# A graph network's propagation hops: scaling and residual in one VectorE step instead of a ScalarE and a VectorE step

**Trace summary.** How to read it: one execution, slowest core, us unless ns; L and a number is a source line. 1 busy time by engine, 2 the same in 40 slices (tenths; PEclk the granted TensorE clock), 3 DMA queues, 4 the chain that set the end, 5 groups by cost and what they waited for, 6 DMA issues and landing times. The chain is left out here.

```text
span 4856.5 us, 58028 instructions
## 1 busy us (share of the span) xinstructions
PE 3204.0 (66%) x14040; PEld 1875.4 (39%) x14040; DVE 3210.1 (66%) x11234; ACT 2646.9 (55%) x5675; POOL 2587.9 (53%) x2478
## 2 busy tenths in 40 slices
PE   5663003555664899997788599996777777777740
PEld 1121001333332555565445344444444444444420
DVE  6663403667675777787888854547778777777760
ACT  0221001222335887866668566657888877888830
POOL 0334774332216446685677232307666777776776
PEclk9555556778876999998789799998889888898865
DMA  3001101222224654453224233314333433433331
GB/s 124 0 0 59 55 1 55 93 87 82 86 95 161 199 158 155 153 170 93 66 63 143 75 119 95 100 60 126 120 120 120 123 123 122 121 122 120 109 93 40
DMA packets 295365, 486.13 MB, mean 100 GB/s; under 512 B 71794, under 2 KB 108771, under 8 KB 294558
## 3 DMA queue, kind: packets, MB, share of 16 engines
q1 hardware_dynamic: 222686, 369.66, 22.2%
q0 software_dynamic: 72384, 113.22, 9.3%
HBM read 257.89 MB, written 226.00 MB: 100 GB/s over the span
## 5 line engine op out<-in xcount | busy, mean ns | idle before, releaser
L2434 POOL DMA_INDIRECT hop_V<-hop_table,g_row x980 | 1023.2, 1044 | 421.6 <-issue 307.7
L326 PE MATMUL src_ps<-w_ident,src_xn 128*128 128x128 f32 x300 | 71.6, 399 | 564.0 <-DVE src_xn L475 563.9
L2495 DVE TENSOR_TENSOR_SCAN hop_agg<-g_follows,hop_agg,hop_ps 128x512 f32<-128x512 uint8 x250 | 319.4, 1278 | 175.7 <-PE hop_ps L2457 174.5
L1664 POOL DMA_INDIRECT layer_V<-table,g_row x294 | 300.8, 1023 | 233.8 <-DMA table<-layer_em 147.2
L413 ACT ACTIVATE src_hT<-src_ps 128x512 f32<-128x512 f32 x75 | 44.8, 598 | 677.0 <-PE src_ps L326 676.4
L1968 POOL DMA_INDIRECT gcn_V<-table,g_row x294 | 304.5, 1036 | 127.6 <-issue 86.0
L2483 ACT ACTIVATE hop_rows<-hop_ps,g_mix 128x128 f32<-128x128 f32 x1000 | 283.9, 369 | 152.4 <-PE hop_ps L2457 151.5
L308 POOL TENSOR_TENSOR src_rs<-src_ve,w_power 128x4 f32<-128x4 f32 x100 | 102.9, 1063 | 471.2 <-DVE src_ve L470 471.2
L2457 PE MATMUL hop_ps<-w_ident,hop_V 128*128 128x128 f32 x1000 | 185.6, 316 | 207.5 <-DMA hop_V<-hop_table,g_row 206.5
L326 PEld LDWEIGHTS src_ps<-w_ident,src_xn 128*128 128x128 f32 x300 | 48.9, 201 | 586.9 <-DVE src_xn L475 586.9
L677 POOL DMA_INDIRECT pairs<-sort_pair,sort_to x100 | 105.0, 1050 | 294.8 <-DVE sort_to L794 272.0
(11 more groups left out here) (527 smaller groups left out, 10146.6 us busy)
## 6 DMA issues: line engine op xcount, KB each, us to landing
hop_table<-hop_rows SPq DMA_DIRECT2D x225, 256.0 KB
table<-src_tap SPq DMA_DIRECT2D x125, 256.0 KB
layer_mean<-mean SPq DMA_DIRECT2D x100, 256.0 KB, 3.0
all_A_x<-in_x SPq DMA_DIRECT2D x98, 256.0 KB
all_B_x<-in_x SPq DMA_DIRECT2D x98, 256.0 KB
out<-all_E_o SPq DMA_DIRECT2D x98, 256.0 KB, 2.1
hop_table<-src_tap SPq DMA_DIRECT2D x75, 256.0 KB, 3.4
table<-layer_em SPq DMA_DIRECT2D x75, 256.0 KB, 2.7
```

Source lines behind the costliest of these rows:

```text
L326: ins = pe.transpose(ps[u][:, c], xn[u][:, c], w["ident"][:])
L1664: pool.indirect_dma_start(V[q % LV][:, t * D:(t + 1) * D], None, T[l], bass.IndirectOffsetOnAxis(g["row"][:, k:k + 1], 0), bounds_check=sl ...
L2434: pool.indirect_dma_start(V[q % HV][:, t * D:(t + 1) * D], None, table(p), bass.IndirectOffsetOnAxis(g["row"][:, k:k + 1], 0), bounds_chec ...
L2495: steps.mark("run", dve.tensor_tensor_scan(agg[q % HA][:], follows[:, span_of(q % NCH)], bank(q)[:], before, ALU.mult, ALU.add))
```

**Old kernel.**

- median of 3 runs: 4856.52 us
- profiled execution, its own time and span: 4858.25 us, 4856.5 us
- busy over the whole span: PE 66%, VectorE 66%, ScalarE 55%, GpSimd 53%
- hop passes: first gather starts, last gather starts: 3284.2 us, 4717.4 us
- GpSimd's gathers waiting for the stores of the hop before: 102.9 us, 8 times, the longest 21.2 us
- the one such wait put down to "issue": at most 12.9 us

**Computes.**

```python
h0 = h
for _ in range(K):                      # K = 10
    hs = h * norm
    msgs = hs[src]
    agg = segment_sum(msgs, dst)
    h = agg * norm * (1.0 - ALPHA) + h0 * ALPHA      # ALPHA = 0.1
x = x + h
```

**Patch.** VectorE reads the transposed sums from PSUM, multiplies by `mix` and adds `YT` in one `scalar_tensor_tensor` for each of the four tiles. ScalarE's step and its semaphore are gone; TensorE's wait for a free bank and the wait for a free row buffer move to VectorE's new step. The scheduler's graph is changed alike, so the static orders are worked out anew.

```diff
@@ -2368,11 +2368,10 @@
         made = [("store", (p - 1) * NCH + j) for j in range(NCH)] if c == 0 and p else []
         for t in tiles_in(c):
             g.add(f"gv{t}", q, "pool", 1.3, due - 10, [("tv", q - HV), *made], 2.5)
-        g.add("tv", q, "pe", 0.5, due, [(f"gv{tiles_in(c)[-1]}", q), ("sm", q - 4)])
+        g.add("tv", q, "pe", 0.5, due, [(f"gv{tiles_in(c)[-1]}", q), ("row", q - 4)])
         g.add("run", q, "dve", 1.27, due, [("tv", q), ("run", q - 1), ("tx", q - HA)])
         g.add("tx", q, "pe", 0.5, due, [("run", q)])
-        g.add("sm", q, "act", 1.65, due, [("tx", q), ("store", q - HR), ("o", q - HR)])
-        g.add("row", q, "dve", 0.69, due, [("sm", q)])
+        g.add("row", q, "dve", 1.15, due, [("tx", q), ("store", q - HR), ("o", q - HR)])
         if p < HOPS - 1:
             g.add("store", q, "sp", 0.06, due, [("row", q)], 2.6)
         else:
@@ -2459,7 +2458,7 @@
 
             def turn_rows(q):
                 pe.wait_ge(v_in[q % HV], arrived(q, HV))
-                wait(pe, "sm", q - 4)
+                wait(pe, "row", q - 4)
                 steps.mark("tv", turn(q, V[q % HV]))
 
             def turn_sums(q):
@@ -2470,20 +2469,7 @@
 
         @block.scalar
         def _(act):
-            def scaled(q):
-                c = q % NCH
-                wait(act, "tx", q)
-                p = q - HR
-                if p >= Q3:
-                    wait(act, "o", p)
-                elif p >= 0:
-                    act.wait_ge(row_out[p % HR], 16 * (p // HR + 1))
-                for t in range(TPC):
-                    e, k = slice(t * D, (t + 1) * D), c * TPC + t
-                    ins = act.activation(rows[q % HR][:, e], bank(q)[:, e], ACT.Identity, scale=g["mix"][:, k:k + 1])
-                steps.mark("sm", ins)
-
-            steps.run({"sm": scaled, **stream_scalar(act, stream)})
+            steps.run(stream_scalar(act, stream))
 
         @block.vector
         def _(dve):
@@ -2495,9 +2481,19 @@
                 steps.mark("run", dve.tensor_tensor_scan(agg[q % HA][:], follows[:, span_of(q % NCH)], bank(q)[:], before,
                                                          ALU.mult, ALU.add))
 
-            def add_tenth(q):
-                wait(dve, "sm", q)
-                steps.mark("row", dve.tensor_tensor(rows[q % HR][:], rows[q % HR][:], YT[:, span_of(q % NCH)], ALU.add))
+            def mixed(q):
+                c = q % NCH
+                wait(dve, "tx", q)
+                p = q - HR
+                if p >= Q3:
+                    wait(dve, "o", p)
+                elif p >= 0:
+                    dve.wait_ge(row_out[p % HR], 16 * (p // HR + 1))
+                for t in range(TPC):
+                    e, k = slice(t * D, (t + 1) * D), c * TPC + t
+                    ins = dve.scalar_tensor_tensor(out=rows[q % HR][:, e], in0=bank(q)[:, e], scalar=g["mix"][:, k:k + 1],
+                                                   in1=YT[:, span_of(c, t, D)], op0=ALU.mult, op1=ALU.add)
+                steps.mark("row", ins)
 
             def output(q):
                 c = q - Q3
@@ -2512,7 +2508,7 @@
 
             dve.memset(agg[HA - 1][:, CH - 1:CH], 0.0).then_inc(zeroed, 1)
             dve.wait_ge(zeroed, 1)
-            steps.run({"run": run_on, "row": add_tenth, "o": output, **stream_vector(dve, stream)})
+            steps.run({"run": run_on, "row": mixed, "o": output, **stream_vector(dve, stream)})
 
 
 def gnn_kernel(nc, a):
```

**Outcome.** Run time stayed within half a per cent, down by 0.18%.

The changed kernel takes 4845.59 us (median of 22 runs, 4835.61 to 4851.59) against 4853.75 us for the kernel before (22 runs beside them, 4846.76 to 4860.11): a ratio of 0.9982, interval 0.9976 to 0.9989, or 8.2 us less. The profiled execution took 4851.32 us, with a span of 4849.5 us.

A forecast was written before the change was run, and what follows sets the result against it. It took GpSimd's gathers to set the pace inside hops, and the path from last gather to next to bound the boundaries; 4 to 5 us of path plus 1 us a boundary, some 12 us in all, gave 4845 us, range 4820 to 4885.

The forecast's parts named there:

- a gain of some 12: At the hop boundaries: shorter path plus ScalarE's queue, some 12 us less in all.
- inside a hop the change moves nothing: Inside a hop: GpSimd's gathers set the pace every 1.30 us, VectorE and ScalarE have slack, so nothing moves.
- 1.85 us of scaling and addition: Boundary path: ScalarE's four scalings, 1.15 us, and VectorE's addition, 0.70 us, go, with one handover.
- up to 1.38 us back: Boundary path: four VectorE operations of 128x128 come in, 344 ns each from SBUF, at most 1.38 us without overlap.
- a guess of 1 us a boundary for ScalarE's queue: Boundaries: scalings no longer stand behind the stream's work in ScalarE's queue, an estimated 1 us saved at each.
- 4 to 5: Nine boundaries: the shorter path of operations, 0.5 us at each, saves 4 to 5 us.
- its 13.2 us: The one boundary shown: path from the last gather's landing at 4283.70 to the next gather at 4296.94, 13.2 us.
- 0.5: Each boundary: scaling and addition out, four VectorE operations in, 0.5 us saved.
- The risk named: Boundaries: VectorE, now fullest, delays scans and rows 3 to 4 us more than saved; about 4885 us; slower 0.26.
- the bound of 0.93: VectorE's load in the stretch 4156 to 4279 us, with 23 chunks: from 0.80 to at most 0.93.
- 0.70 us a chunk: VectorE's added work per chunk: up to 1.38 - 0.68 = 0.70 us.

**Why the forecast time was right and its reasons were not.**

The forecast was 4845 us, 11.5 us below the 4856.5 known then; measured were 4845.59 us, 8.2 us below the 4853.75 of the kernel before beside it. The time was right by luck: a gain of 24.2 us that the forecast put at nothing and a loss of 16.1 us where it put a gain of some 12 left about what it had added up.

**The main cause of the gain: GpSimd's gathers became shorter.** The forecast held that inside a hop the change moves nothing, since VectorE and ScalarE have slack there. That step failed. The 980 gathers set the pace, and their busy time fell from 1023.2 to 999.0 us, 24.2 us less. The old addition read two SBUF tensors (the scaled rows and the tenth rows), and a gather that started while it ran was held up: 1.53 us in place of 1.00 for one that started together with an addition of 0.66 us. Of the 980 gathers before, 230 ran for at least 0.05 us beside such an addition with no operation of the stream near that lengthens them too. The 83 of them that began while the addition ran, or with it, had a mean of 1214 ns; the 147 that had begun before the addition had 1000, as had the 466 that ran beside none (1001; worked out from the trace). The new operation reads the sums from PSUM; 133 gathers began while it alone ran, with a mean of 999 ns. The old addition accounts for the whole: the 87 gathers that began with more than 0.13 us of one still to run took 24.1 us more in all than 0.999 us each. With ScalarE's scaling kept, the order kept and the scaled rows left in PSUM, so that the addition read one operand there, the gathers took 996.4 us and the kernel 4834.48 us against 4859.13, a gain of 24.7 us: neither ScalarE's relief nor a new order was needed for it. The Trainium skill says as much in "SBUF — State Buffer", section "Who interferes with whom": a VectorE instruction with two SBUF inputs contends with a GpSimd instruction that reads SBUF, and one with at most one SBUF input outside the 2-port modes doesn't. This trace agrees, with the 1214 and 999 ns above; the gather takes its row numbers (`g_row`) from SBUF. The same section of the Trainium skill tells of a probe in which `tensor_tensor` was not seen to stall a DMA; here it held up gathers, and the measurement decides. The clue lay in the profile before: the gathers' mean of 1044 ns stood over a usual 1.00 us, and 0.044 us times 980 is 43 us on the engine that sets the pace. Some 20 of the 43 us are still there after the change, beside the stream's operations.

**The boundaries between hops became longer, not shorter.** The forecast took 1.85 us of scaling and addition out of the path, put up to 1.38 us back, added a guess of 1 us a boundary for ScalarE's queue, and came to some 12 us less in all (its terms, 4 to 5 and nine times 1, make 13 to 14). The nine waits at the boundaries rose instead, from 115.8 to 131.9 us (135.6 in a second trace). The failed step is that the path was taken to be made of these operations. It had been read off one boundary, and that was the shortest of the nine: its 13.2 us were counted from 4283.70 us, when three gathers of the hop were still to come; the last ended at 4287.44, and GpSimd's wait was 9.5 us. There, and at two others, the last addition did wait for ScalarE. At the other six ScalarE had finished 0.7 to 1.6 us before the last addition began, and VectorE came to it straight from other work. On the mean of the nine, VectorE was busy 3.2 us with the stream and 0.7 us with the rows of the chunk before, of the 4.0 us from the end of the last scan to the start of the last addition (worked out from the trace). The path is mostly VectorE's fixed order. Two things followed:

- The added work lengthened it. With the new operations in the order of the kernel before, the mean from the end of the last scan to the rows rose from 4.71 us (9.78 - 5.07) to 5.34 and 5.38 in two traces, and the boundaries to 122.6 and 124.1 us.
- The change gave the scheduler other durations and an engine fewer, and it worked out a new order. In that one VectorE does 3.3 us of the stream's work between the last gather and the last scan in place of 1.6, and the last scan ends 2.5 us later (7.54 against 5.07 us behind the last gather). From there to the rows it takes 4.13 us, 0.58 less than before, where 0.5 was forecast; that is chance, since the new order has 2.1 us of the stream's work in this stretch in place of 3.2.

With the hop's steps on TensorE and VectorE due 10 us earlier in the scheduler and the same operations, the boundaries fell to 114.2 us and the kernel took 4833.09 us, 15.6 less than the changed kernel beside it; VectorE's load in a hop was 0.87, no lower than the changed kernel's 0.85.

**The risk named was half right.** The forecast's way to a slower kernel was that VectorE, then the fullest engine, delays scans and rows by 3 to 4 us more than is saved at each boundary. They were delayed, but by 1.8 us net (14.66 - 12.87), in part by VectorE's added work and, by the traces, for about half or more by the order. VectorE's load rose from 0.80 to 0.85 and not to the bound of 0.93: the term was sized as four separate operations of 344 ns against 678, 0.70 us a chunk, and measured 0.44 us, since the four overlap. With 0.44 the forecast's sum gives 0.88; what makes up the rest isn't shown.

**What stays open.** In the traces, the new operations in the order of the kernel before needed 1420.2 and 1420.5 us from the first gather to the end of the last, the changed kernel 1426.6 and 1429.1. The median times don't follow: 4847.83 us (on another chip) and 4849.25, no less than the changed kernel's 4848.66. The profiled executions may not stand for the others here: that of the changed kernel was the longest of its ten (4858.25 us), that of the old order beside it the shortest of its ten (4845.69), and the first gather of the hop passes started anywhere between 3279.0 and 3289.7 us in the eight traces. So it isn't shown that the new order is worse than the old one; what is shown is that the order alone can give the 16 us back. The kernel before was not run with its steps due earlier, so whether it would gain as much is open. How much a given amount of VectorE's work adds isn't settled either: cutting the PSUM addition in four added 0.19 us a chunk and made the mean from the last scan to the rows 0.32 us longer (5.06 against 4.74), but the boundaries stayed at 118.7 us against 118.5, as the last scans ended 0.20 us earlier on the mean.

**What to carry to other kernels.**

When GpSimd issues gathers back to back and sets the pace, look at the mean of one gather against its shortest, and at which VectorE operations run beside the long ones: giving an addition one operand in PSUM in place of SBUF was worth 24.7 us here with no work removed. In a kernel whose engines run a precomputed order, a shorter path of operations is worth only what the order lets through, so look at every boundary and not at one, see at each whether the engine waited for the step that you take out or was still at other work, count the steps of other work that stand between the operations of the path, and see where the scheduler puts them after the change.

**What the runs showed of the hardware that was not expected.**

A gather that begins while a VectorE addition of two SBUF operands runs is held up for about the rest of that addition, less some 0.13 us: 1.533 us where 0.657 were left, 1.256 for 0.388 and 1.183 for 0.316. An addition that begins after the gather doesn't lengthen it: 147 such gathers had a mean of 1000 ns. Four 128x128 operations of 342 ns each, issued in a row, took 1.12 us together and not 1.37.
